# Two unused SBUF tiles that shift the addresses of the weight tiles

### What does this kernel compute?

```python
x = x + tanh(g_xattn) * xattn(ctx, layernorm(x), Wq, Wk, gamma)     # scores, top-k mask, (A + A^T)/2
y = layernorm(x)                                                    # 4 x 256 x 256
g = einsum('bsh,ehi->besi', y, w_gate);  u = einsum('bsh,ehi->besi', y, w_up)   # 8 experts, 176 wide
expert_out = einsum('besi,eih->besh', silu(g) * u, w_down)
moe = einsum('besh,bse->bsh', expert_out, combine)                  # top 2 of 8 experts
shared = (silu(y @ sw_gate) * (y @ sw_up)) @ sw_down                # 704 wide
x = x + tanh(g_ffn) * (moe + shared * sigmoid(y @ shared_gate_w))
```

### What does the change do?

Two tiles that no instruction uses are declared. The first takes 112 x 4 = 448 bytes of each partition in front of `w_hi`, so that `w_hi` and `w_lo` lie at 448 modulo 512 bytes; the second takes 144 x 4 = 576 bytes in front of `yT_hi`. The two make 1024 bytes, so `yT_hi` and all that is declared after it (`h_hi`, `h_lo` among it) keep their place modulo 512. The tiles between (`sim`, `work`, `th1`, `adj`, `base0`, `y` and the small ones) move by 448 bytes. No instruction is added, taken away or moved.

```diff
@@ -62,6 +62,8 @@
 RING = 5
+Y_PAD = 144
+W_PAD = 112
 EARLY = 7
@@ -144,6 +146,7 @@
         raw = sb("raw", [P, RING, PIECE])
+        sb("w_pad", [P, W_PAD])
         w_hi = sb("w_hi", [P, WCOLS], F32R)
         w_lo = sb("w_lo", [P, WCOLS], F32R)
...
@@ -159,6 +162,7 @@
         y = sb("y", [P, 2, D])
+        sb("y_pad", [P, Y_PAD])
         yT_hi = sb("yT_hi", [P, NB, 2 * NTOK], F32R)
         yT_lo = sb("yT_lo", [P, NB, 2 * NTOK], F32R)
```

### What did one profiled run look like?

One profiled execution on the slowest core, in us unless ns is written; L12 is line 12 of the kernel. 1 busy time (PEld: TensorE's weight loads), 2 busy tenths in 40 slices (PEclk: granted clock), 3 DMA queues, 4 the chain that ended last, 5 costly groups with the idle time before them and its releaser, 6 DMA issues.

```text
span 175.8 us, 3615 instructions
## 1 busy us (share of the span) xinstructions
PE 168.8 (96%) x1322; PEld 158.2 (90%) x1322; DVE 132.7 (75%) x439; ACT 75.3 (43%) x140; POOL 84.6 (48%) x92
## 2 busy tenths in 40 slices
PE   7689989999999999999999999999999999999993
PEld 2257558999999999999999999999999999999993
DVE  0799959999998797999979797999777712433451
ACT  3579815775454443432261734322423244223330
POOL 2598929799989242532234405522352124133231
PEclk9955599999999999999999999999999999999999
DMA  4998651612000000011000000210000002010001
GB/s 136 303 402 309 176 194 23 219 23 70 0 2 6 2 0 4 10 20 60 4 0 2 4 0 0 30 44 20 0 6 0 0 4 29 5 62 0 0 0 60
DMA packets 4881, 9.77 MB, mean 56 GB/s; under 512 B 480, under 2 KB 3120, under 8 KB 4864
## 3 DMA queue, kind: packets, MB, share of 16 engines
q1 hardware_dynamic: 4816, 9.47, 18.2%
q0 software_dynamic: 48, 0.08, 0.1%
HBM read 7.98 MB, written 1.05 MB: 51 GB/s over the span
## 4 chain that ended last, share of the span: by engine, by line
PE 90%; DMA 4%; SPq 1%; ACT 1%; DVE 1%; issue 0%; DVEq 0%
PE gate L417 27%; PE up L417 25%; PE down L448 8%; PE down L450 8%; PE down L456 8%; DMA raw<-wpack 4%; PE gate L481 2%; PE sim_ps L313 1%; PE misc L382 1%; PE up L313 1%; PE down L313 1%; PE misc L380 1%; PE misc L365 1%; PE misc L357 1%; PE sim_ps L450 1%; PE sim_ps L456 1%
## 5 line engine op out<-in xcount | busy, mean ns | idle before, releaser
L947 POOL TENSOR_TENSOR h_lo<-h,h_hi 128x512 fp32r<-128x512 f32 (+1 forms) x36 | 42.0, 1168 | 74.8 <-ACT h_hi L607 71.7
L607 ACT ACTIVATE h_hi<-h 128x512 fp32r<-128x512 f32 (+1 forms) x32 | 19.3, 605 | 40.6 <-DVE h L825 34.2
L417 PE MATMUL gate<-yT_hi,w_hi 128*128 128x256 f32 x136 | 35.9, 287 | 0.2
L417 PE MATMUL gate<-yT_hi,w_lo 128*128 128x256 f32 x136 | 34.6, 278 | 0.0
L417 PE MATMUL up<-yT_hi,w_hi 128*128 128x256 f32 x128 | 32.3, 277 | 0.0
L417 PE MATMUL up<-yT_hi,w_lo 128*128 128x256 f32 x128 | 32.3, 276 | 0.0
L448 PE MATMUL down<-w_hi,h_hi 128*128 128x256 f32 x125 | 31.8, 283 | 0.0
L450 PE MATMUL down<-w_lo,h_hi 128*128 128x256 f32 x125 | 31.6, 281 | 0.0
L941 POOL TENSOR_TENSOR w_lo<-raw,w_hi 128x1024 fp32r<-128x1024 f32 (+1 forms) x13 | 29.8, 2298 | 1.7 <-ACT w_hi L517 0.9
L417 PE MATMUL gate<-yT_lo,w_hi 128*128 128x256 f32 x136 | 26.7, 277 | 0.0
L821 DVE TENSOR_TENSOR h<-gate,c_sb 128x512 f32<-128x512 f32 (+1 forms) x24 | 15.4, 641 | 14.8 <-ACT gate L589 14.7
(11 more groups left out here) (154 smaller groups left out, 272.7 us busy)
## 6 DMA issues: line engine op xcount, KB each, us to landing
raw<-wpack SPq DMA_DIRECT2D x12, 512.0 KB, 4.4
xs<-x SPq DMA_DIRECT2D x4, 256.0 KB, 8.0
out<-xs SPq DMA_DIRECT2D x8, 128.0 KB, 1.8
c_sb<-cT SPq DMA_DIRECT2D x4, 128.0 KB
raw<-wpack SPq DMA_DIRECT2D x1, 256.0 KB, 3.9
qk_sb<-qk_in SPq DMA_DIRECT2D x1, 192.0 KB, 6.7
qk_sb<-qk_in SPq DMA_DIRECT2D x1, 96.0 KB, 2.5
const_sb<-const POOLq DMA_DIRECT2D x1, 80.0 KB, 3.5
```

The source lines that it names most:

```text
L417: last = pe.matmul(banks[half][s % 2][:, q * NTOK:(q + 1) * NTOK], w[:, wk], y_part[:, g, k * NTOK:(k + 1) * NTOK], start=(y_part is yT_hi ...
L607: act.activation(h_hi[:, s % 3, 0:cols], h32[:, s % 2, 0:cols], ACT.Copy).then_inc(hhi_done, 1)
L947: pool.tensor_tensor(h_lo[:, s % 3, 0:cols], h32[:, s % 2, 0:cols], h_hi[:, s % 3, 0:cols].bitcast(F32), ALU.subtract).then_inc(hlo_done, 1)
```

### How long did it take before?

| | |
|---|---|
| median of 3 runs | 176.95 us (176.14 to 177.49) |
| the profiled execution's own time | 177.56 us |
| its span, first to last instruction | 175.8 us |
| mean granted TensorE clock | 0.961 (1.00 from 36 us on) |
| PE matmul, busy | 168.8 us (96%), 1322 instructions |
| PE weight load, busy | 158.2 us (90%), 1322 instructions |
| DVE, ACT, POOL, busy | 132.7, 75.3, 84.6 us |
| chain of waits that ended last | PE 90%, DMA 4% |

### Faster or slower?

New time over old: 1.0202, so slower.

With the change the kernel takes 180.12 us, median of 6 runs (179.82 to 181.47), against 176.74 us before (6 runs of the same comparison): ratio 1.0202, 95% interval 1.0175 to 1.0229. The prediction was 176.5 us with a range of 172.0 to 180.0.

The account below looks back on a forecast made before the run. The prediction took TensorE's matmul-to-matmul distance as the bound. Unchanged or very slightly shorter distances gave 176.5 us, range 172.0 to 180.0; half the excess regained would be 4.9 us (172 us), the slower rival 3.6 us more (180.6 us).

Parts of the forecast that it names:

- TensorE bounds the kernel and only the distance of its matmuls can move the end: From about 36 us to the end TensorE never stands still, so waits, buffers and other engines can't be touched.
- the 176: Matmuls said to start in 20 us at full granted clock, whether VectorE is busy 17.53 or 6.93 us.
- The likeliest case is that the distances stay or shrink very slightly: Gate, up and down matmuls keep their distances or gain slightly: 176.5 us; chance 0.37 of ending within 1%.
- The prediction's rival for a slower kernel: Gate and up, with unequal operand places, run at 117.9 ns: 792 times 4.6 ns, 180.6 us; slower by over 1%: 0.27.
- The ceiling of 9.7 us for a gain: Excess over 106.7 ns per matmul, if all from operand places: at most 5.2 us gate and up, 4.5 us down.
- A single figure of 113.3 ns per gate or up matmul: Distance between gate and up matmuls, read from twelve at 152.79 to 154.15 us; 6.6 ns each unexplained by columns.

### Why was the prediction wrong?

**The main cause.** The pads brought the weights (the stationary operand of the gate and up matmuls) from 64 bytes past yT (their moving operand) to the same place modulo 512. With that, a gate or up matmul follows the one before it after 120.0 ns in settled rows instead of mostly 113.4; the mean over their rows went from 116.3 to 121.2 ns, times 792 matmuls 3.9 us, less 0.4 us on the down matmuls, of 3.4 us measured (176.74 to 180.12 us). Two runs show it from both sides: moving yT alone to the weights' place, with the weights left where they were, cost as much (180.51 us, 120.0 ns); moving weights, yT and h all by the 448 bytes cost nothing (176.73 us, 113.3 ns in settled rows). In the change the weights moved against h as well, but where yT alone was moved they kept their place against it; what the two slow kernels share is that weights and yT lie at the same place. Putting the weights 64 bytes past yT again by moving yT along, with h left behind, gave back only 1.6 of the 3.4 us (178.56 us): no row settled at 120.0 ns any more, but most at 117.7 and three in ten matmuls at 113.4.

**TensorE bounds the kernel and only the distance of its matmuls can move the end: right.** It stayed busy for 20.00 us of 20 at full granted clock, and the matmuls counted in them fell from 176 to 170 or 171, in a stretch with 16.90 us of VectorE work and in one with 7.04 alike. (The prediction read the 176 as starts; they include matmuls that were still in the pipeline, and 173 started. The conclusion doesn't hang on it.) Moving the tiles that the other engines use in between left the time at a ratio of 1.0028 (0.9998 to 1.0057).

**"The likeliest case is that the distances stay or shrink very slightly": this step failed.** In the sum it put what the new places do to the gate and up matmuls at nothing or a slight gain; they measured 4.9 ns more each (a mean of 121.2 ns after 116.3), 3.9 us. It left out a simple reading of addresses: they say that the change makes two places equal which were 64 bytes apart. The prediction's rival for a slower kernel supposed the reverse, that gate and up would now get unequal operand places and fall to the pace of the down matmuls. Its price, 792 times 4.6 ns, 3.6 us and 180.6 us, was nearly what came (0.5 us high), and the range left it out; but that it came so near is luck, as its reason was wrong. The number was borrowed from the down matmuls, and equal places don't bring those to the shorter distance: with h moved to the weights' own place they had a mean of 119.1 ns (118.9 before), and the kernel took 176.88 us.

**The ceiling of 9.7 us for a gain, if all that a matmul takes above 106.7 ns came from placement, was not approached by any run.** Of the placements that were run none brought a settled row below 113.4 ns on average; whether another would, stays open.

**A single figure of 113.3 ns per gate or up matmul was also a step too simple.** The rows that it was read from had settled at the shorter of two distances. Others in the same trace stay at 117.5 ns from the second of their 24 matmuls to the last, with the same operands; with them and the slower starts of rows the mean was 116.3. What picks the one or the other for a row isn't settled. With weights and yT 64 bytes apart, at 448 and 384, the kernel took 178.56 us with h at 32 and 176.73 us with h at 480; 30% of the distances of the first were at the shorter value, and 77% of the second. But h is not the whole of it: the two kernels differ in other tiles behind yT too, and with only the tiles between weights and yT moved the share fell from 77 to 64%, though h stayed. In the kernel with h at 32 and yT at 384, two of the three rows of 24 that follow the same four transposes settled at the longer distance and one at the shorter.

**What stays open.** The runs show that the distance follows the relative place of the two operands; what the two reads share inside the chip they don't show. The Trainium skill, in "TensorE: Matmul & The Clock Gate", section "Step-by-step: what each phase is for", says that loading the next tile's weights doesn't steal SBUF read bandwidth from the running matmul. For the pace of the matmuls the traces here don't bear this out: with yT moved and nothing else that TensorE reads, gate and up settled at 113.4 or 117.7, at 117.7, at 119 or at 120.0 ns, and the weight loads of gate and up grew from 188 ns to between 190 and 192 under the change. There the measurement decides; that it is read bandwidth that runs short, no run here shows.

### What carries over to other kernels?

When TensorE runs back to back with a new 128x128 float32r block for every 256 columns, where tiles lie against one another can be worth about two per cent: here 176.7 to 180.7 us with no instruction changed. Print the addresses of stationary and moving tiles before judging any edit that adds, removes or resizes a tile in front of them, since a harmless allocation can shift one against the other; moving all of them together by 448 bytes left the time as it was here (176.73 us). Judge such an edit from the distance of starts in settled rows and from the count of matmuls in a fixed stretch, because TensorE stayed busy for all of each stretch here, in the fast kernel and in the slow one.

### What did the runs show of the hardware?

- Matmuls that each load a new block do not have one cost: with the same operands a row settles, mostly within about five matmuls, at 113.4 or at 117.7 ns (weights 64 bytes past yT modulo 512), and at full clock keeps it to the row's end.
- The settled distance of the gate and up matmuls depends on the relative place of weights and yT: 120.0 ns at 0 and at 256 bytes, 119 on average at 128, 117.7 at 192. Moving all by 448 bytes left 113.4 ns and 176.73 us, so the absolute place didn't count there.
- The down matmuls, where h is stationary and the weights move, hardly react: means of 118.0 to 119.2 ns in all traces, 119.1 with h and weights at equal places.
